# Writing out the work up to the second graph of a hypergraph layer engine by engine, with W2 turned before it is scaled

## The edit

The two slots ahead of the first graph are replaced by a `prelude` for each engine, in which the operations stand in an order of their own; slot 0 is altered too, and the steady loop keeps its order.

- TensorE does 8 and then 12 extra transposes of the identity (`warm`) around the first incidence transpose. W2 is turned raw, in the prelude, instead of after scaling in slot 0.
- gamma and beta are loaded as 8 rows of 128 and turned into columns, instead of being broadcast to 128 partitions. The scaling by gamma of the turned W2 is split between ScalarE and VectorE, reading PSUM; GpSimd adds halves; the mean over the units comes from two matmuls with a tile of ones, between the halves of `hidden` of graph 0. beta W2^T comes the same way.
- For graph 0, `hb_hi` is made by ScalarE and `hb_lo` by VectorE with per-partition scalars, one operation per block; for graph 1 `hb_lo` is made so by VectorE.
- VectorE centres W2 between the two tiles of graph 0's first layer (`centre_w2`), and splits it (`split_w2`) after the split of the turned hidden layer.
- The loads of biases and of x of graph 1 change places.

The core of the diff (declarations, semaphores and unchanged code left out):

```diff
+        def run(eng, slot, prelude, ahead=2):
+
+            prelude()
...
             load_adj(0, 0)
             sp.dma_start(wrow_in[:, :], adj[:, 0, :]).then_inc(s_wrow, 16)
+            sp.dma_start(gb_in[0:HT_, :], gamma.rearrange("(k p) -> k p", p=P)).then_inc(s_gb, 16)
+            sp.dma_start(gb_in[HT_:2 * HT_, :], beta.rearrange("(k p) -> k p", p=P)).then_inc(s_gb, 16)
             load_x(0, 0)
             sp.dma_start(w1_in[:, :, :], W1.rearrange("(k p) d -> p k d", p=P)).then_inc(s_w1, 16)
             sp.dma_start(w2_in[:, :, :], W2.rearrange("(k p) h -> p k h", p=P)).then_inc(s_w2, 16)
-            sp.dma_start(gamma_all[:, :], rows(gamma)).then_inc(s_gamma, 16)
             load_adj(0, 1)
+            sp.dma_start(b1_all[:, :], rows(b1)).then_inc(s_b1, 16)
+            load_x(0, 1)
             sp.dma_start(b2_all[:, :], rows(b2)).then_inc(s_b2, 16)
-            sp.dma_start(b1_all[:, :], rows(b1)).then_inc(s_b1, 16)
-            sp.dma_start(beta_all[:, :], rows(beta)).then_inc(s_beta, 16)
-            load_x(0, 1)
...
+            def prelude():
+                slot(-1, 0)
+                slot(-1, 1)
+
+            run(sp, slot, prelude, ahead=4)
...
-            def hidden(m, j):
-                wait(pe, p_hi_done, ones_(m, j))
-                wait(pe, r_lo_tile, tiles(m, j - 1, 1))
...
+            def hidden(m, j, t):
+                if t == 0:
+                    wait(pe, p_hi_done, ones_(m, j))
+                    wait(pe, r_lo_tile, tiles(m, j - 1, 1))
...
+                ins.then_inc(Z_tile, 1)
...
-            def setup():
+            def warm(count):
+
+                for _ in range(count):
+                    pe.transpose(warm_ps, ident[:, :], ident[:, :])
+
...
+                pe.wait_ge(s_gb, 32)
+                pe.transpose(gb_ps, gb_in[:, :], ident[0:2 * HT_, 0:2 * HT_]).then_inc(s_colT, 1)
...
-            def setup_w2():
-
-                pe.wait_ge(s_w2c, OT)
+
+            def transpose_w2():
+
+                pe.wait_ge(s_w2, 16)
                 for k in range(HT_):
                     for o in range(OT):
                         ins = pe.transpose(w2_ps[k // 2][:, k % 2, o * P:(o + 1) * P],
-                                           w2_c[:, o, k * P:(k + 1) * P], ident[:, :])
+                                           w2_in[:, o, k * P:(k + 1) * P], ident[:, :])
                     if k % 2:
...
+            def mean_w2():
+
+                pe.wait_ge(s_gbc, 1)
+                pe.wait_ge(s_w2gs, 1)
+                for k in range(2):
+                    ins = pe.matmul(mean_ps, ones[:, :], w2_gs[:, k, :], start=(k == 0), stop=(k == 1))
+                ins.then_inc(s_w2m, 1)
+
+            def beta_row():
+
+                pe.wait_ge(s_w2bs, 1)
+                pe.wait_ge(s_w2c, 2)
+                for k in range(2):
+                    ins = pe.matmul(beta_ps, ones[:, :], w2_bs[:, k, :], start=(k == 0), stop=(k == 1))
                 ins.then_inc(s_bT, 1)
+
+            def prelude():
+                warm(8)
+                transpose_h(-1, 2)
+                transpose_columns()
+                warm(12)
+                build_a(-1, 2)
+                transpose_w1()
+                transpose_w2()
+                aggregate_x(-1, 2)
+                transpose_h(-1, 3)
...
             def slot(m, j):
                 if known(m, j):
                     if number(m, j) == 0:
                         pe.wait_ge(s_w1h, DT)
                         pe.wait_ge(s_w1l, DT)
-                    hidden(m, j)
-                if number(m, j) == 0:
-                    setup_w2()
+                    hidden(m, j, 0)
+                    if number(m, j) == 0:
+                        mean_w2()
+                    hidden(m, j, 1)
                 if known(m, j - 1):
                     if number(m, j) == 1:
                         pe.wait_ge(s_bw2, 1)
...
+            def columns_out():
+
...
+                dve.tensor_copy(gb_col[:, :], gb_ps).then_inc(s_gbc, 1)
...
-            def setup_w2_sums():
-
-                dve.wait_ge(s_w2g, OT)
-                dve.tensor_reduce(w2_part[:, :, :], w2_g[:, :, :].rearrange("p o (a b) -> p o a b", b=SUMS),
-                                  AX_X, ALU.add).then_inc(s_w2s, 1)
-
-            def setup_w2_centre():
-
-                dve.wait_ge(s_w2s, 1)
-                dve.tensor_reduce(w2_sum[:, :], w2_part[:, :, :], AX_X, ALU.add).then_inc(s_w2s, 1)
-                dve.wait_ge(s_w2s, 2)
-                dve.tensor_scalar(w2_shift[:, :], w2_sum[:, :], -1.0 / DH, None, ALU.mult).then_inc(s_w2m, 1)
+            def gamma_w2():
+
+                dve.wait_ge(s_gbc, 1)
+                dve.wait_ge(s_w2T, 2)
+                for k in range(2):
+                    ins = dve.tensor_scalar(w2_g[:, 2 + k, :], w2_ps[1][:, k, :], gb_col[:, 2 + k:3 + k], None,
+                                            ALU.mult)
+                ins.then_inc(s_w2g_d, 1)
+
+            def centre_w2():
+
                 dve.wait_ge(s_w2m, 1)
-                for o in range(OT):
-                    dve.tensor_scalar(w2_c[:, o, :], w2_g[:, o, :], w2_shift[:, o:o + 1], None,
-                                      ALU.add).then_inc(s_w2c, 1)
-
-            def setup_w2():
+                dve.wait_ge(s_w2g_a, 1)
+                dve.wait_ge(s_w2g_d, 1)
+                for k in range(2):
+                    dve.scalar_tensor_tensor(w2_c[:, 2 * k:2 * k + 2, :],
+                                             mean_ps.unsqueeze(1).broadcast_to([P, 2, DO]), -1.0 / DH,
+                                             w2_g[:, 2 * k:2 * k + 2, :], ALU.mult, ALU.add).then_inc(s_w2c, 1)
+
+            def split_w2():
                 for k in range(2):
                     dve.wait_ge(s_w2h, k + 1)
-                    dve.tensor_tensor(w2_lo[:, 2 * k:2 * k + 2, :], w2_ps[k],
-                                      w2_hi[:, 2 * k:2 * k + 2, :].bitcast(F32),
-                                      ALU.subtract).then_inc(s_w2l, 1)
-
-            def setup_beta_row():
+                    dve.tensor_tensor(w2_lo[:, 2 * k:2 * k + 2, :], w2_c[:, 2 * k:2 * k + 2, :],
+                                      w2_hi[:, 2 * k:2 * k + 2, :].bitcast(F32), ALU.subtract).then_inc(s_w2l, 1)
+
+            def beta_row_out():
                 dve.wait_ge(s_bT, 1)
                 dve.tensor_copy(beta_w2[:, :], beta_ps).then_inc(s_bw2, 1)
+
+            def hb_low_early(m, j):
+
+                wait(dve, edge_lo_done, ones_(m, j))
+                wait(dve, ht_tile, tiles(m, j, 1))
+                wait(dve, A_tile, tiles(m, j - 1, 1))
+                for k in range(ET):
+                    ins = dve.tensor_scalar(hb_lo[:, k, :], ht[:, k, :].bitcast(F32), edge_inv_lo[:, k:k + 1], None,
+                                            ALU.mult)
+                ins.then_inc(hb_lo_done, 1)
+
+            def prelude():
+                incidence(-1, 2)
+                columns_out()
+                edge_weight(0, 0)
+                edge_guard(-1, 2)
+                edge_recip(-1, 2)
+                edge_split(-1, 2)
+                hb_low_early(-1, 2)
+                for t in range(CT):
+                    split_a(-1, 2, t)
+                    node_weight(-1, 2, t)
+                node_guard(-1, 2)
+                node_recip(-1, 2)
+                split_w1()
+                gamma_w2()
+                incidence(-1, 3)
+                node_inverse(-1, 2)
+                split_p(-1, 2)
+                edge_guard(-1, 3)
+                edge_recip(-1, 3)
+                edge_split(-1, 3)
 
...
-                if known(m, j + 1) and i != -1:
+                if known(m, j + 1):
                     edge_weight(m, j + 1)
                 if known(m, j + 2):
                     incidence(m, j + 2)
                 if known(m, j):
                     conv1_out(m, j, 0)
+                    if i == 0:
+                        hb_low_early(m, j + 1)
+                        centre_w2()
                     conv1_out(m, j, 1)
-                    stats1(m, j, 0)
                     if i != 0:
+                        stats1(m, j, 0)
                         stats1(m, j, 1)
...
                 if i == 0:
-                    setup_w2()
+                    stats1(m, j, 0)
                     stats1(m, j, 1)
...
                 if i == 0:
-                    setup_beta_row()
+                    split_w2()
...
-                if i == -1:
-                    setup_w2_sums()
+                if i == 0:
+                    beta_row_out()
...
-            def setup_w2():
+            def gamma_w2():
+
+                act.wait_ge(s_gbc, 1)
+                act.wait_ge(s_w2T, 1)
                 for k in range(2):
-                    act.wait_ge(s_w2T, k + 1)
-                    act.copy(w2_hi[:, 2 * k:2 * k + 2, :], w2_ps[k]).then_inc(s_w2h, 1)
-
-            def setup_beta():
-
-                act.wait_ge(s_w2b, OT)
-                for o in range(OT):
```

(205 more changed lines are left out.)

## The program it belongs to

```python
def hypergraph_conv(x, adj, W, b):
    H = (adj != 0).astype(x.dtype)
    w = adj.reshape(N, -1)[:, :C]                 # first row of adj, per graph
    xw = jnp.einsum('ncd,hd->nch', x, W)
    Dn = jnp.einsum('nce,ne->nc', H, w)           # inverted where > 0
    Be = H.sum(axis=1)                            # inverted where > 0
    m = Be[:, :, None] * jnp.einsum('nce,nch->neh', H, xw)
    return Dn[:, :, None] * jnp.einsum('nce,neh->nch', H, m) + b

h = jax.nn.relu(hypergraph_conv(x, adj, W1, b1))  # W1: 512 x 256
h = layer_norm(h, gamma, beta)                    # over 512 units
y = hypergraph_conv(h, adj, W2, b2) + x           # W2: 256 x 512
return _layernorm(x + y)
```

## Where the time went without the edit

| what | value |
|---|---|
| time, median of 3 (lowest to highest) | 361.41 us (360.8 to 362.18) |
| profiled execution: time, span | 360.41 us, 358.6 us |
| busy share of the span: TensorE, VectorE, ScalarE, GpSimd | 95%, 89%, 68%, 61% |
| TensorE busy in the slices 0-5, 5-10, 10-15, 15-20, 20-25, 25-30 us | 0.93, 2.35, 3.96, 4.05, 4.91, 4.82 us |
| first adjacency tile made (VectorE, start) | 3.48 us |
| first matmul of the hidden layer: graph 0, graph 1 (start) | 14.70 us, 27.44 us |
| first matmul of the first projection (start) | 23.77 us |
| mean granted TensorE clock | 0.997 |

### Profiler output for the unedited kernel

How to read it: one execution, slowest core, us unless ns; L and a number is a source line. 1 busy time by engine, 2 the same in 40 slices (tenths; PEclk the granted TensorE clock), 3 DMA queues, 4 the chain that set the end, 5 groups by cost and what they waited for, 6 DMA issues and landing times.

```text
span 358.6 us, 10695 instructions
## 1 busy us (share of the span) xinstructions
PE 341.0 (95%) x2964; PEld 337.6 (94%) x2964; DVE 319.6 (89%) x1082; ACT 245.1 (68%) x588; POOL 217.8 (61%) x268
## 2 busy tenths in 40 slices
PE   2889999999999999999999999999999999999982
PEld 2779999999999999999999999999999999999971
DVE  4899889999999999999999999999999999999984
ACT  3476566777767767776676777667677776767644
POOL 3766756655676565567657555765665577566430
PEclk9999999999999999999999999999999999999998
DMA  7522221231223112133311212222122222210002
GB/s 243 156 60 62 58 90 63 58 91 59 88 88 88 58 58 88 58 88 88 88 61 56 88 62 84 88 88 65 56 84 70 76 88 88 58 53 6 29 32 88
DMA packets 15262, 27.33 MB, mean 76 GB/s; under 512 B 1649, under 2 KB 2321, under 8 KB 15249
## 3 DMA queue, kind: packets, MB, share of 16 engines
q1 hardware_dynamic: 15248, 27.17, 24.7%
HBM read 18.78 MB, written 8.39 MB: 76 GB/s over the span
## 4 chain that ended last, share of the span: by engine, by line
PE 91%; DVE 5%; ACT 2%; issue 1%; DMA 1%; ACTq 0%; DVEq 0%
PE zr L390 16%; PE ys L416 16%; PE aps L372 9%; PE ys L421 8%; PE zr L395 8%; PE qs L433 8%; PE zr L404 7%; PE aps L355 4%; PE aps L357 4%; PE aps L377 4%; PE qs L438 4%; PE ts L341 2%; DMA adj_in<-in_adj_dram 1%; DVE r_lo L639 1%; DVE hb_lo L719 0%
## 5 line engine op out<-in xcount | busy, mean ns | idle before, releaser
L965 POOL TENSOR_TENSOR hb_hi<-ht,edge_inv 128x512 fp32r<-128x512 f32 x32 | 33.5, 1046 | 75.4 <-DVE edge_inv L706 75.4
L390 PE MATMUL zr<-w_hi,p_hi 128*128 128x256 f32 x256 | 64.9, 278 | 0.8 <-ACT p_hi L872 0.8
L390 PE MATMUL zr<-w_lo,p_hi 128*128 128x256 f32 x256 | 64.8, 277 | 0.0
L988 POOL TENSOR_TENSOR x_lo<-x_in,x_hi 128x512 fp32r<-128x512 f32 x32 | 41.4, 1292 | 36.1 <-ACT x_hi L884 36.1
L416 PE MATMUL ys<-w_hi,r_hi 128*128 128x256 f32 x256 | 62.4, 278 | 0.5 <-ACT r_hi L855 0.5
L416 PE MATMUL ys<-w_lo,r_hi 128*128 128x256 f32 x256 | 62.2, 278 | 0.0
L844 ACT CAST y_hi<-y 128x256 fp32r<-128x256 f32 x64 | 26.0, 407 | 52.0 <-DVE y L658 52.0
L850 ACT ACTIVATE r<-v 128x512 f32<-128x512 f32 x64 | 40.3, 630 | 26.5 <-DVE v L557 26.4
L958 POOL TENSOR_TENSOR y_lo<-y,y_hi 128x256 fp32r<-128x256 f32 x64 | 47.3, 739 | 14.9 <-ACT y_hi L844 13.6
L563 DVE BATCH_NORM_STATS2 st<-r 128x6 f32<-128x512 f32 x64 | 44.2, 691 | 9.9 <-ACT r L850 9.7
L557 DVE SCALAR_TENSOR_TENSOR v<-zr,node_inv,b_all 128x512 f32<-128x512 f32 x64 | 47.6, 745 | 3.2 <-PE zr L395 1.2
(11 more groups left out here) (89 smaller groups left out, 1005.3 us busy)
## 6 DMA issues: line engine op xcount, KB each, us to landing
adj_in<-in_adj_dram SPq DMA_DIRECT2D x32, 256.0 KB, 2.7
x_in<-in_x_dram SPq DMA_DIRECT2D x32, 256.0 KB, 2.6
out_dram<-out_sb SPq DMA_DIRECT2D x32, 256.0 KB, 2.0
w_in<-in_L_gnn_W_dram SPq DMA_DIRECT2D x2, 512.0 KB, 5.5
gamma_all<-in_L_gnn_gamma_dram SPq DMA_DIRECT2D x1, 256.0 KB, 6.0
b_all<-in_L_gnn_b_dram SPq DMA_DIRECT2D x1, 256.0 KB, 8.5
beta_all<-in_L_gnn_beta_dram SPq DMA_DIRECT2D x1, 256.0 KB, 8.7
b_all<-in_L_gnn_b_dram SPq DMA_DIRECT2D x1, 128.0 KB, 7.6
```

The lines of the kernel that those rows point to most:

```text
L390: pe.matmul(z_ps[t][:, cols], p_hi[:, k, at], w[:, k, cols], start=(k == 0 and w is w1_hi), stop=False)
L988: pool.tensor_tensor(x_lo[:, :, :], x_in[j % 2][:, :, :], x_hi[:, :, :].bitcast(F32), ALU.subtract).then_inc(x_lo_done, 1)
```

## A guess before measuring

TensorE was taken to bound the kernel from about 27 us, VectorE's chain before that. Terms 1.8 + 1.4 + 0.7 - 0.5 - 0.9 = 2.5 us gained gave 358.9 us, 357.0 to 360.7 in 8 cases of 10.

## Timing with the edit

Change in run time: +0.5%.

The changed kernel took 363.19 us (363.01 to 363.53), the kernel before 361.13 us in the same comparison: ratio 1.005, 95% interval 1.0032 to 1.0068, so it is half a per cent slower. Its profiled execution took 363.01 us with a span of 361.2 us (before: 360.41 and 358.6).

What follows compares the result with a forecast made beforehand.

Steps and rivals of the forecast that it cites:

- TensorE is the limit from about 27 us: Loop: TensorE busy throughout its 240 us, so only an earlier start of graph 1's hidden layer (27.44 us) gains time, undiminished.
- Ahead of that point TensorE mostly waits: Before about 27 us: VectorE carries the chain, so extra matmuls for warming, means and beta cost almost nothing.
- The first build of A starts 1.8 us earlier.: Start of the prologue: hb_lo by per-partition scalings, hb_hi off GpSimd; build near 7.8 us instead of 9.62.
- The centring costs 1.28 us instead of 2.67, 1.4 us less.: VectorE ahead of graph 0's first output: new centring of W2, shaped like w2_lo's split, saves 1.4 us.
- The partial sums of 1.20 us become 0.5: VectorE in the prologue: two small scalings replace the partial sums, saving 0.7 us.
- Graph 1's hb_lo adds 0.5 us: VectorE in the prologue: it takes on graph 1's hb_lo, about 0.5 us more.
- The projection can no longer start early, 0.9 us lost: After the hidden layer's last split: W2's later split leaves all 2.7 us or so of projection, instead of 1.81.
- The named way to the slower side: Prologue: late GpSimd sums delay mean matmuls, hidden layer's second half and W2's split; 2.5 us gain gone, 1 us more; slower: 0.06.

## Afterwards

### Why the prediction was wrong

The main cause: in the new order four GpSimd operations on 128x512 tiles (the sum for W2's mean, hb_hi and x_lo of graph 1, the sum for the beta row) fall beside short VectorE operations that read only SBUF, ahead of the moment at which TensorE is saturated, and VectorE stands still until each GpSimd operation ends. Four VectorE operations took 4.63 us (1.24 + 0.91 + 1.51 + 0.97) where they take 1.33 with GpSimd idle (0.15 + 0.16 + 0.42 + 0.60): 3.3 us, of which 1.9 came back at the start of graph 1 in that run. With GpSimd kept idle there the kernel took 361.31 us instead of 363.19; with one GpSimd operation, x_lo, merely put off, 362.20. The second cause is the place of W2's split: put back ahead of the split of the hidden layer, 362.41 us; with both undone, 360.45 us, faster than the 361.42 of the kernel before.

Point by point:

- "TensorE is the limit from about 27 us, the loop does not change, only the start of graph 1's hidden layer can move the end." Right in the main: it started 2.20 us later and the time rose 2.06. It moved 0.89 us earlier with x_lo put off, 1.92 with GpSimd idle and 2.82 with both causes undone, and the time fell 0.99, 1.88 and 2.74 us; with the split of W2 put back alone 1.10 us earlier gave only 0.78.
- "Ahead of that point TensorE mostly waits", so extra matmuls "are nearly free". Not so from 10 us on: before the change TensorE was busy for 4.91 us of the slice from 20 to 25 us and about 4 of each 5 us from 10 to 20. With GpSimd idle and the mean made by four matmuls, which took 1.89 us instead of 1.02, TensorE carried the chain from 13 to 19.6 us.
- "The first build of A starts 1.8 us earlier." Nearly: 1.54 us (8.08 instead of 9.62). The low part of graph 0's edge inverse, just ahead of hb_lo, took 1.18 us behind GpSimd's x_lo, where it had taken 0.91 behind GpSimd's hb_hi: the 0.27 us that are missing. At the first matmul of graph 0's hidden layer the changed kernel was still 1.49 us ahead (13.21 instead of 14.70).
- "The centring costs 1.28 us instead of 2.67, 1.4 us less." The size was right, 1.28 us. "The partial sums of 1.20 us become 0.5": they became 0.87 us, so 0.3 us less and not 0.7.
- "Graph 1's hb_lo adds 0.5 us": it added 0.97, because half of it waited for GpSimd.
- "The projection can no longer start early, 0.9 us lost": right in kind, 1.1 us in size. From the end of the last split to graph 1's first matmul it was 2.90 us, and 1.81 before.
- The step that failed is the silent one: every VectorE operation was priced at its length without GpSimd beside it, while the prediction itself had put hb_lo's 1.72 us down to a busy GpSimd. It took the gain of removing that collision, and of the 2.67 us centring, which also ran beside GpSimd operations, and did not ask where the GpSimd operations of the new order would land. They landed on node_inv (1.1 us more), on the low part of the edge inverse (0.7) and on the incidence (1.1): 2.9 us more, not in the sum. The 0.7 cannot count in full, as TensorE was itself busy with the first half of the hidden layer until 15.93 us.

With the measured terms the sum is -1.5 - 1.4 - 0.3 + 1.0 + 1.1 + 2.9 = 1.8 us later, against the 2.20 measured; at least 0.4 us are not assigned. From moment to moment the account closes: graph 0's hidden layer started 1.49 us earlier (13.21), its second output ended 0.89 us later (20.98 instead of 20.09), the last split ended 1.11 us later (26.74 instead of 25.63), graph 1's hidden layer started 2.20 us later. So 2.4 us were lost between 13 and 21 us, where the GpSimd operations stand, although the centring got 1.4 us shorter there; 0.2 us up to the last split; and 1.1 us behind it.

The named way to the slower side was GpSimd's sums holding up the mean and with it the second half of the hidden layer, 362.4 us. The side was right, and so was its last step, the split of W2 at the end of the chain; its first and main step was not. The mean was not late: its matmuls ran at 15.76 us, and the second half of the hidden layer was done at 18.18, 2 us before VectorE came to it at 20.24. GpSimd hurt through VectorE's own operations, not through its results.

The Trainium skill, "SBUF — State Buffer", section "SBUF: two separate sides", says that VectorE and GpSimd share a port pair as "an exclusive lock, not a bandwidth split", which concerns VectorE operations in a two-port mode or, against a GpSimd operation that reads SBUF, with two SBUF inputs. The traces agree where they can show it: node_inv (two SBUF inputs) ends 0.02 us after GpSimd's sum, and the output v, with one input in PSUM, keeps its 0.74 us beside GpSimd. The incidence has one SBUF source and ends 0.28 us after x_lo, which fits a two-port mode by that section of the Trainium skill; in which mode it ran no trace shows.

Not settled: what each of the other three GpSimd operations costs by itself, since only x_lo was moved alone; what the 20 warming transposes are worth, since no run left them out; and why the changed kernel loses another 0.36 us between graph 2 and graph 27. Nor did a run move the first x_lo away from graph 0's edge inverse: by the rows the first build of A could then start when ScalarE's hb_hi ends, at 7.06 instead of 8.08 us, an estimated gain of at most 1 us.

### What to carry to other kernels

When a prologue is reordered, write GpSimd's new operations against VectorE's and mark every VectorE operation with two inputs in SBUF: each can cost the rest of a GpSimd operation, a two-element one as much as a large one. Mark also the large ones with one SBUF source, such as the incidence and hb_lo here. Not every operation that reads only SBUF was held: in the kernel before, with one SBUF source each, a reduce of 32 elements took 0.18 us at 15.20, inside GpSimd's product with beta (14.28 to 16.84), and statistics of 512 elements took 0.68 us at 23.43, most of it beside GpSimd's residual sum (22.63 to 23.92). A gain that comes from ending one such collision is kept only if the moved work does not make another on the same chain. And where a consumer needs two operands split by one engine, split first the one that lets it start.

### What the runs showed of the hardware

A VectorE operation on two elements per partition took 0.15 us alone and 1.24 us beside a GpSimd operation of 1.32 us. In the first 28 us of the changed kernel four such operations, with two SBUF inputs, started while a GpSimd operation ran, and each ended 0.02 us after it (at 7.33, 14.06, 16.07 and 27.90 us). And TensorE's first matmuls ran at different rates under the same clock reading: the eight turnings of W1 took 1.97 us before, after 2.2 us in which TensorE stood, and 1.04 us in the changed kernel, where 20 extra transposes and the first build of A run ahead of them, though the granted clock of those stretches reads 1.00, the upper level of 2.4 GHz, in both. The first eight extra transposes took 1.97 us too.
